# Two-layer cross-attention: partition halves for the two sequences of a tile, full-array products gathered in two runs

**Profile.** One profiled execution on the slowest core, in us unless ns is written; L12 is line 12 of the kernel. 1 busy time (PEld: TensorE's weight loads), 2 busy tenths in 40 slices (PEclk: granted clock), 3 DMA queues, 4 the chain that ended last, 5 costly groups with the idle time before them and its releaser, 6 DMA issues. The chain is left out here.

```text
span 1128.0 us, 42281 instructions
## 1 busy us (share of the span) xinstructions
PE 1028.6 (91%) x16955; PEld 800.0 (71%) x16955; DVE 691.2 (61%) x1894; ACT 736.3 (65%) x1347; POOL 305.2 (27%) x650
## 2 busy tenths in 40 slices
PE   4499999989985799999999999699899999989998
PEld 3377777767764688888788888467676776667886
DVE  5346767767655666766766665235454555449995
ACT  3145656556655688888888888335565655548996
POOL 7545655555311000000000000333333333102110
PEclk9569999999997899999999999859999999999999
DMA  8411111111100000000000000012111111100111
GB/s 246 119 43 55 54 49 55 51 52 41 40 22 3 1 1 1 0 0 0 0 0 0 0 0 1 30 52 62 50 59 55 56 54 53 46 7 10 47 38 56
DMA packets 53370, 42.47 MB, mean 38 GB/s; under 512 B 16784, under 2 KB 42128, under 8 KB 53200
## 3 DMA queue, kind: packets, MB, share of 16 engines
q1 hardware_dynamic: 50976, 39.61, 11.4%
q0 software_dynamic: 352, 0.27, 0.2%
q10 hardware_dynamic: 1872, 0.14, 0.1%
HBM read 16.93 MB, written 4.19 MB: 19 GB/s over the span
## 5 line engine op out<-in xcount | busy, mean ns | idle before, releaser
L780 DVE TENSOR_REDUCE top<-ps_w 128x16 f32<-128x1024 f32 x128 | 156.8, 1225 | 202.3 <-PE ps_w L531 202.3
L933 PE MATMUL g_ps<-g_h_lo,w_hi 128*128 128x512 f32 x512 | 206.3, 403 | 0.0
L934 PE MATMUL g_ps<-g_h_hi,w_hi 128*128 128x512 f32 x512 | 202.2, 395 | 0.0
L1149 DVE TENSOR_TENSOR g_h_lo<-g_h,g_h_hi 128x512 fp32r<-128x512 f32 x192 | 132.6, 691 | 91.7 <-ACT g_h_hi L1097 87.8
L531 PE MATMUL ps_w<-qk_sets,qk_t 32*64 32x128 f32 x4096 | 161.8, 292 | 2.8 <-DMA qk_sets<-qk_t 2.8
L668 ACT ACTIVATE qk_t<-ps_mid,qk_bias 128x256 f32<-128x256 f32 x128 | 53.8, 472 | 166.9 <-PE ps_w L534 144.7
L534 PE MATMUL ps_w<-qk_sets,qk_t 32*64 32x128 f32 x4096 | 153.1, 280 | 1.0 <-ACT prob_t L646 0.8
L646 ACT ACTIVATE prob_t<-ps_w 128x1024 f32<-128x1024 f32 x128 | 129.6, 1012 | 31.0 <-PE ps_w L534 30.6
L130 POOL TENSOR_TENSOR front_rstd<-front_spread,minus_half 128x4 f32<-128x4 f32 x32 | 33.4, 1043 | 409.8 <-DVE front_spread L123 409.8
L531 PEld LDWEIGHTS ps_w<-qk_sets,qk_t 32*64 32x64 f32 x4096 | 127.3, 138 | 22.7 <-issue 17.7
L1097 ACT ACTIVATE g_h_hi<-g_h 128x512 fp32r<-128x512 f32 x192 | 121.6, 633 | 18.7 <-DVE g_h L1159 14.7
(11 more groups left out here) (180 smaller groups left out, 2084.5 us busy)
## 6 DMA issues: line engine op xcount, KB each, us to landing
qk_sets<-qk_t SPq DMA_DIRECT2D x256, 64.0 KB, 1.9
ctx_in<-in_ctx SPq DMA_DIRECT2D x32, 128.0 KB, 2.2
ctx_in<-in_ctx_t SPq DMA_DIRECT2D x32, 128.0 KB, 2.2
out_x<-x_res SPq DMA_DIRECT2D x16, 256.0 KB, 2.3
raw_mid<-in_L_ffn_h_w SPq DMA_DIRECT2D x2, 1024.0 KB, 8.6
shift<-minus_top_hi SPq DMA_DIRECT2D x128, 8.0 KB
shift<-minus_top_lo SPq DMA_DIRECT2D x128, 8.0 KB
x_res<-in_x SPq DMA_DIRECT2D x2, 512.0 KB, 11.0
```

What stands on the lines that cost most here:

```text
L780: nc.vector.tensor_reduce(out=top[:, i % 2, half, :], in_=bank_pair(half).rearrange("p (a q) -> p a q", q=SEQ), op=ALU.max, axis=AX.X).the ...
L933: nc.tensor.matmul(out, w_hi, x_lo, start=first and w_lo is None, stop=False)
L934: return nc.tensor.matmul(out, w_hi, x_hi, start=False, stop=last)
L1149: nc.vector.tensor_tensor(h_lo[level][:, o, :], h[:, o % 2, :], h_hi[level][:, o, :].bitcast(F32), ALU.subtract).then_inc(lo_ready[level], 1)
```

**Old kernel.**

| | us |
|---|---|
| median of 3 runs | 1136.94 |
| lowest, highest | 1136.07, 1147.6 |
| profiled execution, time | 1129.94 |
| profiled execution, span | 1128.0 |

**Task.**

```python
x = x + _L0_xattn_ref(_layernorm(x), ctx, ctx, ...)   # norms on q and k/v, gate sigmoid(qn @ Wg), layer norm on the output
x = x + _L0_ffn_ref(_layernorm(x), ...)               # silu gate, two gelu levels, ternary weights
x = x + _L1_xattn_ref(_layernorm(x), ctx, ctx, ...)   # plain
x = x + _L1_ffn_ref(_layernorm(x), ...)               # relu
...
scores = jnp.einsum('bqhd,bkhd->bhqk', q, k) * scale
attn = jax.nn.softmax(scores, axis=-1)
out = jnp.einsum('bhqk,bkhd->bqhd', attn, v).reshape(B, S, D)
out = out @ Wo + bo
```

**Patch.** Each tile of 128 rows holds two sequences, b = 0 and 1. The partition halves of the score banks, of the probabilities and of the zero-padded V tile now hold these two sequences for one head; before, they held two heads of one sequence. One score product covers the four heads of a row group (256 columns, before 128). The V tile, now v_by_head, keeps its size. V comes from two products of 128 x 128 a unit, before eight of 128 x 64, and goes to the PSUM bank of Q and K. The layout of the value weights loses its permutation.

TensorE's step goes: half step, product with V, transposes of the heads, Q and K, half step, transpose of the maxima, transposes of the sums, output product, gate and V, transposes of the inputs. The maxima's transpose stood behind those of the sums before. On ScalarE the second exponential of a step moves ahead of the negated maxima. In the first layer the last scaling and the residual add move from VectorE to GpSimd; GpSimd's normalisation subtracts the mean itself and drops two small operations a unit. VectorE's order changes with these; qk_t has five buffers (before four); av, heads_out and out_t have one (before two), and y_gain two (before one). The diff, cut:

```diff
-        prob_t = sb("prob_t", [P, 2, GROUPS, UNIT_TILES, PER_TILE, 2, SEQ])
-        av = sb("av", [P, 2, UNIT_TILES, 2, P])
+        prob_t = sb("prob_t", [P, 2, GROUPS, UNIT_TILES, SETS, SEQ])
+        av = sb("av", [P, GROUPS, P])
...
-                    for m in range(SEQS):
-                        at = slice(m * SEQ, (m + 1) * SEQ)
-                        for h2 in range(2):
+                    for k in range(UNIT_TILES):
+                        for b in range(PER_TILE):
+                            at = slice((PER_TILE * k + b) * SEQ, (PER_TILE * k + b + 1) * SEQ)
                             for g in range(GROUPS):
                                 rows = slice(32 * g, 32 * (g + 1))
-                                out = ps_w[h2 * SEQ:(h2 + 1) * SEQ, g * 512 + m * P:g * 512 + (m + 1) * P]
+                                out = ps_w[b * SEQ:(b + 1) * SEQ, g * 512 + k * 256:g * 512 + (k + 1) * 256]
...
-                                    score = nc.tensor.matmul(out, qk_t[rows, s, 0, at], qk_sets[rows, s, h2:SETS:2, 1, at], start=True, stop=True)
+                                    score = nc.tensor.matmul(out, qk_t[rows, unit % QKT, 0, at], qk_sets[rows, unit % UNROLL, :, 1, at],
+                                                             start=True, stop=True)
...
                 def step(j):
                     half_step(j - 2, 0, j, 1)
...
+                        for k in range(UNIT_TILES):
+                            for g in range(GROUPS):
+                                for c in range(SETS):
+                                    last = nc.tensor.matmul(ps_av[PAIR_COLS * c:PAIR_COLS * (c + 1), g * P + k * SEQ:g * P + (k + 1) * SEQ],
+                                                            t.v_by_head[:, i % UNROLL, k * HEADS + g * SETS + c, :],
+                                                            prob_t[:, i % 2, g, k, c, :], start=True, stop=True)
                         last.then_inc(pv_done, 1)
                     i = j - 4
                     if on(i):
+                        wait(pe, heads_ready, i + 1)
+                        wait(pe, turned_taken, upto(j + 3))
+                        wait(pe, top_split, upto(j))
+                        for b in range(PER_TILE):
+                            last = nc.tensor.transpose(ps_turn[:, b * P:(b + 1) * P], heads_out[:, b, :], t.ident[:, :])
+                        last.then_inc(heads_t_done, 1)
...
+                        wait(pe, v_taken, upto(j + 1))
+                        if gated:
+                            wait(pe, gate_exp_ready, upto(j + 1))
                         nc.tensor.matmul(ps_mid[:, 0:UNIT], wq, turned[:, i % TURNED, 0, :], start=True, stop=True)
                         nc.tensor.matmul(ps_mid[:, UNIT:2 * UNIT], wk, from_ctx, start=True, stop=True).then_inc(qk_done, 1)
 
                     half_step(j - 2, 1, j + 1, 0)
...
                         nc.tensor.transpose(ps_turn[0:32, 0:P], top[:, i % 2, :, :].rearrange("p h a -> p (h a)"),
                                             t.ident[:, :]).then_inc(top_turned, 1)
+                    i = j - 3
+                    if on(i):
+                        wait(pe, av_taken, i + 1)
+                        for g in range(GROUPS):
+                            last = nc.tensor.transpose(ps_av[:, g * P:(g + 1) * P], av[:, g, :], t.ident[:, :])
+                        last.then_inc(sums_back, 1)
+                    i = j - 4
+                    if on(i):
+                        wait(pe, out_t_ready, i + 1)
+                        wait(pe, y_taken, i)
+                        for k in range(UNIT_TILES):
+                            last = nc.tensor.matmul(ps_y[:, k * P:(k + 1) * P], out_t[:, k * P:(k + 1) * P], wo, start=True, stop=True)
+                        last.then_inc(y_done, 1)
...
+                        wait(pe, qk_taken, upto(j + 3))
...
-                        for m in range(SEQS):
-                            for h2 in range(2):
-                                last = nc.tensor.matmul(ps_vy[h2 * SEQ:(h2 + 1) * SEQ, m * SEQ:(m + 1) * SEQ], from_ctx[:, m * SEQ:(m + 1) * SEQ],
-                                                        wv[:, h2 * SEQ:(h2 + 1) * SEQ], start=True, stop=True)
+                        for k in range(UNIT_TILES):
+                            last = nc.tensor.matmul(ps_mid[:, k * P:(k + 1) * P], from_ctx[:, k * P:(k + 1) * P], wv, start=True, stop=True)
                         last.then_inc(v_done, 1)
...
                         last.then_inc(qk_taken, 1)
+                    if on(j - 2):
+                        exps(j - 2, 1)
                     i = j
                     if on(i):
                         wait(act, top_turned, i + 1)
...
-                    i = j - 4
+                    i = j - 5
                     if gated and on(i):
                         wait(pool, y_spread_ready, i + 1)
...
+                        wait(pool, y_gain_ready, i + 1)
+                        for k in range(UNIT_TILES):
+                            last = nc.gpsimd.tensor_scalar(y_gain[:, i % 2, k, :], y_gain[:, i % 2, k, :], y_scale[:, i % UNROLL, k:k + 1], 0.0,
+                                                           ALU.mult, ALU.add)
+                        last.then_inc(y_scaled, 1)
+                        wait(pool, y_scaled, i + 1)
+                        wait(pool, biased, i + 1)
+                        nc.gpsimd.tensor_tensor(t.x[:, span(i, UNIT)], y_gain[:, i % 2, :, :].rearrange("p k d -> p (k d)"),
+                                                t.x[:, span(i, UNIT)], ALU.add).then_inc(x_done, 1)
```

More of the change, by code:

```diff
@@ L254, in _ @@
                 act.wait_ge(turned, 12)
[L255 to L258, removed]
+                act.activation(t.wa[:, 1, :, :].rearrange("p n d -> p (n d)"), ps[:, 3, :], ACT.Copy).then_inc(l1_turned_taken, 1)
                 act.wait_ge(ff1_weights_loaded, 32)
@@ L341, in _ @@
                 s = float(HEAD_DIM) ** -0.5
+                nc.vector.memset(t.v_by_head[:, :, :, :], 0.0).then_inc(chain, 1)
+                dve.wait_ge(chain, 1)
+                for b in range(PER_TILE):
+                    c0 = PER_TILE * HEAD_DIM + b
+                    nc.vector.memset(t.v_by_head[b * SEQ:(b + 1) * SEQ, :, :, c0:c0 + 1], 1.0)
                 for g in range(11):
@@ L398, in attention @@
     SEQS = UNIT_TILES * PER_TILE
-    TURNED, CTX = 3, 5
+    TURNED, CTX, QKT = 3, 5, 5
     def on(i):
@@ L588, in step @@
                     half_step(j - 2, 1, j + 1, 0)
[L590 to L597, removed]
                     i = j
@@ L608, in step @@
                         wait(pe, turned_taken, i + 1)
[L609 to L612, removed]
+                        wait(pe, qk_taken, upto(j + 3))
                         if gated:
                             for k in range(UNIT_TILES):
-                                last = nc.tensor.matmul(ps_vy[:, UNIT + k:UNIT + k + 1], turned[:, i % TURNED, 0, k * P:(k + 1) * P],
+                                last = nc.tensor.matmul(ps_mid[:, UNIT + k:UNIT + k + 1], turned[:, i % TURNED, 0, k * P:(k + 1) * P],
                                                         t.gate_col[:, :], start=True, stop=True)
                             last.then_inc(gate_done, 1)
-                        for m in range(SEQS):
-                            for h2 in range(2):
-                                last = nc.tensor.matmul(ps_vy[h2 * SEQ:(h2 + 1) * SEQ, m * SEQ:(m + 1) * SEQ], from_ctx[:, m * SEQ:(m + 1) * SEQ],
-                                                        wv[:, h2 * SEQ:(h2 + 1) * SEQ], start=True, stop=True)
+                        for k in range(UNIT_TILES):
+                            last = nc.tensor.matmul(ps_mid[:, k * P:(k + 1) * P], from_ctx[:, k * P:(k + 1) * P], wv, start=True, stop=True)
                         last.then_inc(v_done, 1)
@@ L645, in exps @@
                     wait(act, pv_done, i - 1)
-                    nc.scalar.activation(prob_t[:, i % 2, 2 * half:2 * half + 2, :, :, :, :].rearrange("p g k b m q -> p (g k b m q)"),
+                    nc.scalar.activation(prob_t[:, i % 2, 2 * half:2 * half + 2, :, :, :].rearrange("p g k m q -> p (g k m q)"),
                                          bank_pair(half), ACT.Exp).then_inc(exp_done, 1)
@@ L651, in step @@
                         exps(j - 2, 0)
+                    i = j - 3
+                    if on(i):
+                        wait(act, pv_done, i + 1)
+                        wait(act, sums_back, i)
+                        nc.scalar.activation(av[:, :, :].rearrange("p g q -> p (g q)"), ps_av[:, :], ACT.Copy).then_inc(av_taken, 1)
                     i = j - 4
@@ L654, in step @@
                         wait(act, heads_t_done, i + 1)
[L655 to L662, removed]
+                        wait(act, y_done, i)
+                        nc.scalar.activation(out_t[:, :].rearrange("p (k b q) -> p b k q", k=UNIT_TILES, b=PER_TILE),
```

(99 more changed lines are left out.)

69 lines of the change are left out of this document (21 added, 48 removed).

**Predicted.** The prediction took TensorE to bound the kernel: 32 us from shorter blocks and 6 us of issue stalls make 38 us off 1137 us. It predicted 1100 us, 1072 to 1126 in 8 of 10 cases.

**After the run.** The edit saved 5.7% of the run time.

The kernel after takes 1073.87 us in the median of 4 runs (1072.51 to 1074.1), the kernel before 1136.51 us beside it. The ratio is 0.943, with a 95% interval from 0.9366 to 0.9495: 5.7% faster, 63 us. The profiled executions went from 1128.0 to 1071.9 us of span. The forecast was 1100 us; the result lies at the low end of its range. The profiled execution of the kernel before (1129.94 us) was faster than all four of these runs (1133.07 to 1147.6), so the profiles account for 56 us and not for the whole 63.

What follows compares the result with a forecast made beforehand.

Steps and rivals of the forecast that it cites:

- The bound: First attention stage: TensorE bounds it, busy 94 of 100 us; what the other engines gain is worth nothing by itself.
- The blocks: TensorE's blocks in the attention stages: V, head transposes and scores together save 0.5 us a unit, 32 us over 64 units.
- The scores: Score half steps on TensorE: half as many instructions of twice the columns save only starts, an estimated 0.2 us a unit.
- V with the input transposes: Two full V products on TensorE, and input transposes no longer following a change of shape: 0.2 us a unit saved together.
- The heads' transposes: Head transposes on TensorE, moved beside the Q and K products: about 0.25 us in place of 0.37, 0.1 us saved.
- The stalls: TensorE idle before the product with V, put down to issue, some 30 us over both stages: 6 us expected back.
- The feared wait: Second layer: input transposes wait for the maxima split, now behind the second exponential; maybe 0.3 us idle a unit, 10 us.
- The way to the other side: TensorE waits 0.8 us more in every unit for the maxima or the heads, 51 us, making 1150 us.

**Why the change gained more than was forecast.**

The main cause of the 63 us is that TensorE, which bounds the attention stages, does a unit of two tiles in 0.65 us less (8.31 to 7.65 us in the first layer, 8.04 to 7.39 in the second: about 40 us over the 64 units), and hardly stalls any more: idle time that no semaphore explains fell from 18.2 to 1.0 us. The largest single piece is the score product of 256 columns. With 128-column scores put back alone the kernel took 1110.9 us against 1073.9, and 21.9 us of stalls were back. In the profiles, the span fell by 56 us.

- **The bound.** The forecast took TensorE for the bound and gave the other engines' gains no value. This held in the first layer, where it is busy for 100.0 of 100 us after, while GpSimd rose to 94.5 and VectorE to 77.7 without lengthening a unit. In the second layer TensorE is busy for 96.9 of 100 us and waits 0.22 us a unit for the maxima. GpSimd's new work did cost something at the start: the first unit's scores begin 1.7 us later than before, behind a wait for the normalised inputs of 17.2 us where it was 15.4.
- **The blocks.** The forecast summed 0.5 us a unit, 32 us; 0.65 us and about 40 us were measured. Its three terms came to 0.41 us in the first layer. The scores were put at 0.2 us and save 0.18 (each half step 1.57 to 1.48). V with the input transposes was put at 0.2 and gives 0.14 in the first layer, but nothing in the second, where a wait for the maxima takes it up: V in eight products again cost 6.5 us in all. The heads' transposes were put at 0.1 and give 0.09. Missing in the sum were the full-array blocks whose neighbours changed: the output product went from 0.55 to 0.44 us, the gate from 0.44 to 0.37, the transposes of the sums from 0.49 to 0.44. With the head transposes alone put back between two blocks of small tiles, 9.6 us came back, 0.20 us a unit; half of it was paid by the Q product behind, not by the transposes. The Trainium skill, "TensorEngine Tiling (Array Packing)", Key Properties, says that changing the tiling mode drains the engine; the trace agrees, with about 0.1 us at either edge: the block that small tiles follow took 0.09 us more, the one behind small tiles 0.10.
- **The stalls: the step that failed.** The forecast saw 5.9 us of idle time per 100 us ahead of the product with V, took it for some 30 us over both stages, and expected a quarter fewer matmul instructions to give back "6 us of it", about in proportion. There were 18.2 us in all, as the second layer has 5.8 of them and not some 15, and 17 us came back, by the distances between units about 20. So the idle time was put too high and the share that comes back far too low. The cost isn't proportional to the count. With 16955 or 16187 matmul records the profiles of three kernels have 12 to 22 us of stalls; with 12859 or 12091, those of three have 0 to 1. A pause of 1.0 us a unit ahead of the product with V took them from 21.9 to 1.5 us at 16699 records, behind it only to 10.6. So the stalls come where the stream is dense, and thinning it takes them away altogether. The packets of the instruction queue, 129 of 16.4 KB before and 91 after, point to a late fetch of instructions: all 18 stalls of the kernel before end 1.2 to 1.6 us after one of these packets has ended, most of them in the middle of a block without any wait. No run changed the fetch itself, so that it is the cause remains an inference, though a close one. The Trainium skill, "Runtime: NRT & Kernel Launch", Instruction fetch mechanics, has the instructions refilled in blocks of 16 KiB, which the packets confirm, and calls the cost mostly hidden; here it was not, at 18.2 us.
- **The feared wait.** The forecast saw 0.3 us of idle time a unit in the second layer, because the second exponential now goes ahead of the negated maxima. The idle time was there before (0.25 us in a unit) and is 0.22 us after. The maxima are now transposed first: from their transpose to that of the inputs it is 1.13 us before and 1.83 after, and the transposes of the sums and the output product fill the added time. That ScalarE's new order made the maxima later is the likely reason for the longer way, but was not tested. With the scores, V and head transposes all put back and the rest of the change kept, the second layer still took 7.70 us a unit in place of 8.04; that kernel took 1113.9 us, 19 us under the 1132.8 of the kernel before beside it. The forecast gave the reordering no such gain.
- **The way to the other side,** 0.8 us of new waits a unit, didn't come: over the whole span TensorE waits 2.9 us for the heads (3.5 before) and 8.5 us for the maxima (8.1 before).

**What to carry to other kernels.**

Where an unrolled TensorE stream of small tiles is the bound, count its instructions as well as its columns: wider operands stream the same columns with half the instructions, and may take away idle time marked "issue" altogether, not in proportion. Measure such stalls by the distances between units too, as the rows of idle time showed 15.8 of 20.4 us here. Price a full-array block between small-tile blocks at both of its edges, and put independent full-array work in front of the one that waits for another engine.

**What the runs showed of the hardware that was not expected.**

GpSimd's normalisation was one operation of 0.45 us for 128 x 128 as multiply and add with two per-partition scalars; as subtract and multiply it takes 0.80 us, in both layers (columns: shortest, median, longest in ns, first and last start):

```profile
L730 POOL TENSOR_SCALAR normed<-x_res,rstd,offset x128: 450/453/462, 39.8 to 959.6; 128x128 f32<-128x128 f32 x128
```

```profile
L715 POOL TENSOR_SCALAR normed<-x_res,moments,rstd x128: 785/796/1152, 40.1 to 908.5; 128x128 f32<-128x128 f32 x128
```

The order of the operations and the tile of one scalar changed together, and no run parts them. Together with the scale and the add taken over from VectorE it brought GpSimd to 94.5 of 100 us in the first layer.

The stalls come in groups. In the first layer of the kernel before, they lie near 142 to 172, 222 to 253 and 302 to 323 us, about 80 us apart, where a unit takes 8.3 us; in the second layer they come about every 50 us. In the first two groups each stall comes 14 products later in its block than the one before, and all end 1.2 to 1.6 us after a packet of the instruction queue has ended. This fits a boundary between packets that drifts against the unit.
